# Products multiplied 512 columns at once, with accumulators and the order of products dealt out anew

### What is the reference?

```python
w = weights[subjects]                       # one 128 x 128 matrix for each sample
x = x + einsum('bct,bcd->bdt', x, w)        # x: 128 x 128 x 1024, float32
H = einsum('btd,od->bto', x, W)             # W: 1024 x 1024, shared
xa = einsum('btd,brd->btr', x, A[adapter_idx])        # rank 16
delta = einsum('btr,bor->bto', xa, Bm[adapter_idx]) * scalings[adapter_idx][:, None, None]
out = x + H + delta
```

### What was edited?

Products without rank columns (P6, P7, P3, and the second four of the direct products of each of the first two pairs) are multiplied 512 columns at once into one bank of their accumulator, by `multiply_wide`; P3 of the last pair stays in halves of 256 columns. P3 moves from accumulator b to a and is no longer added to P5, so VectorE forms one more sum, U4 = U2 + P5; P4 moves from a to c. In all Strassen pairs but the last the order of products becomes P1, P2, P6, P7, P4, P5, P3, and of u's blocks C11, C21, C22, C12; the last pair keeps the old orders. The queues of VectorE and ScalarE are reordered to match, and in the last pair VectorE copies the last but one block out before it splits the last piece. The waits and the places in `chain` and in the banks follow from this. ScalarE's reordered queue, the further waits and the places are left out here.

```diff
 PRODUCTS = ["P1", "P2", "P5", "P4", "P6", "P7", "P3"]
 RANKED = 4
 LEFT = {"P1": "A11", "P2": "A12", "P3": "S4", "P4": "A22", "P5": "S1", "P6": "S2", "P7": "S3"}
-ACCUMULATOR = {"P6": "a", "P7": "a", "P4": "a", "P5": "b", "P3": "b", "P1": "c", "P2": "c"}
-ORDER = ["P1", "P2", "P6", "P5", "P7", "P4", "P3"]
+ACCUMULATOR = {"P6": "a", "P7": "a", "P3": "a", "P5": "b", "P1": "c", "P2": "c", "P4": "c"}
+WIDE = ["P6", "P7", "P3"]
+ORDER = ["P1", "P2", "P6", "P7", "P4", "P5", "P3"]
+LAST_ORDER = ["P1", "P2", "P6", "P5", "P7", "P4", "P3"]
...
 D = len(DIRECT)
 PLAIN = len(DIRECT[0])
 FIRST_BLOCKS = ["C11", "C21", "C12", "C22"]
-U_BLOCKS = ["C11", "C22", "C21", "C12"]
+U_BLOCKS = ["C11", "C21", "C22", "C12"]
+LAST_BLOCKS = ["C11", "C22", "C21", "C12"]
 SAMPLE_OF = {"C11": 0, "C12": 0, "C21": 1, "C22": 1}
 HALF_OF = {"C11": 1, "C12": 0, "C21": 1, "C22": 0}
...
+        def acc_wide(n):
+            return acc[n][:, 0, :]
+        def plain_data(g, name):
+            n = DIRECT_ACCUMULATOR[g][name]
+            return by_piece(acc_wide(n)) if name in ("C12", "C22") else acc_data(n)
...
+        def last_piece(c):
+            return acc["ab"[c]][:, 0, 0:PIECE]
...
         def r_mix_bank(s, g):
+            if g >= D:
+                return acc["a"][:, 1, s * P:(s + 1) * P]
             return acc["ca"[s]][:, 0, SPARE:SPARE + P] if g else z_ps[:, s, 0:P]
...
-                to, other, n, p = {"U2": (1, 0, "a", "P6"), "U3": (2, 0, "a", "P7"), "C22": (2, 2, "b", "P5"),
-                                   "C21": (0, 0, "a", "P4"), "C12": (1, 1, "b", "P3")}[name]
+                to, other, n, p = {"U2": (1, 0, "a", "P6"), "U3": (2, 0, "a", "P7"), "U4": (1, 1, "b", "P5"), "C22": (chain_place("C22", g), 2, "b", "P5"),
+                                   "C21": (chain_place("C21", g), 2, "c", "P4"), "C12": (1, 1, "a", "P3")}[name]
...
-                    dve.wait_ge(u2_ready if name == "C12" else u3_ready, turn(g))
-                ready = {"U2": u2_ready, "U3": u3_ready}.get(name) or c_summed[name]
-                nc.vector.tensor_tensor(by_piece(chain[:, to, :]), acc_data(n), by_piece(chain[:, other, :]), ALU.add)\
+                    dve.wait_ge({"U4": u2_ready, "C12": u4_ready}.get(name, u3_ready), turn(g))
+                ready = {"U2": u2_ready, "U3": u3_ready, "U4": u4_ready}.get(name) or c_summed[name]
+                source = by_piece(acc_wide(n)) if p in WIDE else acc_data(n)
+                nc.vector.tensor_tensor(by_piece(chain[:, to, :]), source, by_piece(chain[:, other, :]), ALU.add)\
...
             def save_r_part(g):
-                dve.wait_ge(product_done["P5"], turn(g))
+                p, n = ("P4", "c") if g < PAIRS - 1 else ("P5", "b")
+                dve.wait_ge(product_done[p], turn(g))
                 if g > D:
                     dve.wait_ge(r_summed, turn(g - 1))
-                nc.vector.tensor_copy(r_sum[:, 0, :], acc_rank("b")).then_inc(r_part_saved, 1)
+                nc.vector.tensor_copy(r_sum[:, 0, :], acc_rank(n)).then_inc(r_part_saved, 1)
...
             def pair(g):
                 n = base(g) + AHEAD
-                last = g == PAIRS - 1
                 pair_start(g)
                 split_left(n + 2)
                 sum_chain("U2", g)
                 split_left(n + 3)
+                split_b(0, g)
+                sum_chain("U3", g)
+                split_quads(0, g + 1)
+                split_left(n + 4)
+                sum_chain("C21", g)
                 save_r_part(g)
+                fill_stack(0, g)
+                split_u("C21", g)
+                split_left(n + 5)
+                split_g(g + 1)
+                split_b(1, g)
+                sum_r(g)
+                sum_chain("C22", g)
+                split_r(1, g)
+                split_u("C22", g)
+                sum_chain("U4", g)
+                split_left(n + 6)
+                split_quads(1, g + 1)
+            def last_pair(g):
+                n = base(g) + AHEAD
+                pair_start(g)
+                split_left(n + 2)
+                sum_chain("U2", g)
+                save_r_part(g)
+                sum_chain("U4", g)
                 split_b(0, g)
                 sum_chain("U3", g)
                 sum_chain("C22", g)
-                if not last:
-                    split_quads(0, g + 1)
                 fill_stack(0, g)
-                split_left(n + 4)
-                if last:
-                    split_b(1, g)
+                split_b(1, g)
                 split_u("C22", g)
-                split_left(n + 5)
-                if not last:
-                    split_g(g + 1)
                 sum_r(g)
                 sum_chain("C21", g)
                 split_r(1, g)
                 split_u("C21", g)
-                if last:
-                    sum_piece(0)
-                    fill_stack(1, g)
-                    split_piece(0)
-                    sum_piece(1)
-                    split_piece(1)
-                    copy_last_but_one()
-                else:
-                    split_left(n + 6)
-                    split_quads(1, g + 1)
-                    split_b(1, g)
+                sum_piece(0)
+                fill_stack(1, g)
+                split_piece(0)
+                sum_piece(1)
+                copy_last_but_one()
+                split_piece(1)
...
-            def multiply_last(to, n, p):
+            def multiply_last(n, p):
                 hi, lo = table(p)
                 for b in range(2):
+                    if b:
+                        pe.wait_ge(u4_ready, turn(PAIRS - 1))
+                        pe.wait_ge(c_summed["C22"], turn(PAIRS - 1))
+                        pe.wait_ge(r_part_saved, turn(PAIRS - 1))
                     for k in range(KH):
                         if b and k == 0:
                             mix_r(1, PAIRS - 1)
                         for part, side in ((left_hi, hi), (left_hi, lo), (left_lo, hi)):
-                            done = mm(to[:, b, QUAD:QUAD + PIECE], part[:, n % LEFT_RING, k, :],
-                                      side[:, k, b * PIECE:(b + 1) * PIECE], start=False,
+                            done = mm(last_piece(b), part[:, n % LEFT_RING, k, :], side[:, k, b * PIECE:(b + 1) * PIECE],
+                                      start=k == 0 and part is left_hi and side is hi,
                                       stop=k == KH - 1 and part is left_lo, skip_group_check=True)
                     done.then_inc(product_done[p], 1)
+            def multiply_wide(to, n, p, starts, made=False):
+                hi, lo = table(p)
+                for k in range(KH):
+                    if made and k in [a for a, _ in pieces(p)]:
+                        pe.wait_ge(table_hi[p], parts_up_to(p, k))
+                        pe.wait_ge(table_lo[p], parts_up_to(p, k))
+                    for part, side in ((left_hi, hi), (left_hi, lo), (left_lo, hi)):
+                        done = mm(to, part[:, n % LEFT_RING, k, :], side[:, k, :],
+                                  start=starts and k == 0 and part is left_hi and side is hi,
+                                  stop=k == KH - 1 and part is left_lo, skip_group_check=True)
+                return done
...
                     rank_only(acc["b"], DIRECT_LEFTS[0].index("P1"), 0)
                     rank_only(acc["c"], DIRECT_LEFTS[0].index("P7"), 2)
+                if q >= len(FIRST_LEFTS):
+                    multiply_wide(acc_wide(n), left, right, starts, made=g == 0).then_inc(first_done, 1)
+                    return
                 done = multiply(acc[n], left, slot, right, ranked_from, starts, made=g == 0,
                                 before=(HK, rank_of_first) if (g, q) == (0, 2) else None)
                 if (g, q) == (0, 3):
...
                 if p == "P7":
                     pe.wait_ge(u2_ready, turn(g))
                 if p == "P4":
-                    pe.wait_ge(u3_ready, turn(g))
+                    pe.wait_ge(u_lo_ready["C11"], g + 1)
+                    pe.wait_ge(r_lo_ready[0], g + 1)
                 if p == "P5":
                     if g > D:
-                        pe.wait_ge(c_summed["C12"], turn(g - 1))
+                        pe.wait_ge(u4_ready, turn(g - 1))
+                        pe.wait_ge(c_summed["C22"], turn(g - 1))
+                        pe.wait_ge(r_summed, turn(g - 1))
                     else:
                         pe.wait_ge(u_lo_ready["C22"], g)
                 if p == "P3":
-                    pe.wait_ge(c_summed["C22"], turn(g))
-                    pe.wait_ge(r_part_saved, turn(g))
+                    pe.wait_ge(u3_ready, turn(g))
+                made, starts = g == D, p not in ("P2", "P7")
                 if n == len(seq) - 1:
-                    multiply_last(acc[ACCUMULATOR[p]], n, p)
+                    multiply_last(n, p)
+                elif p in WIDE:
+                    multiply_wide(acc_wide(ACCUMULATOR[p]), n, p, starts, made).then_inc(product_done[p], 1)
                 else:
```

(143 more changed lines are left out.)

24 lines of the change are left out of this document (14 added, 10 removed).

### What did one profiled run look like?

How to read it: one execution, slowest core, us unless ns; L and a number is a source line. 1 busy time by engine, 2 the same in 40 slices (tenths; PEclk the granted TensorE clock), 3 DMA queues, 4 the chain that set the end, 5 groups by cost and what they waited for, 6 DMA issues and landing times.

```text
span 223.8 us, 4656 instructions; the slowest of 8 cores (221.9 to 223.8 us)
## 1 busy us (share of the span) xinstructions
PE 215.0 (96%) x1622; PEld 205.6 (92%) x1622; DVE 159.1 (71%) x246; ACT 113.6 (51%) x214; POOL 108.5 (48%) x100
## 2 busy tenths in 40 slices
PE   7899999999999998999999999999899999999993
PEld 7789999988999998999999998999899999999992
DVE  2566999998997169794789549764879439752772
ACT  4455688563564333761645544471564544460533
POOL 3546866168728308672775446571946364310000
PEclk9999999999999999999999999999999999999998
DMA  6999924861114860077406560369108840432113
GB/s 143 286 310 324 283 70 129 212 226 47 50 47 126 191 199 4 3 211 229 176 0 199 142 245 30 74 179 309 52 1 204 194 190 29 126 119 86 47 47 141
DMA packets 14581, 31.77 MB, mean 142 GB/s; under 512 B 2144, under 2 KB 2400, under 8 KB 14560
## 3 DMA queue, kind: packets, MB, share of 16 engines
q1 hardware_dynamic: 11088, 20.98, 29.4%
q0 software_dynamic: 3328, 10.50, 18.1%
q10 hardware_dynamic: 144, 0.02, 0.1%
HBM read 23.09 MB, written 8.39 MB: 141 GB/s over the span
## 4 chain that ended last, share of the span: by engine, by line
PE 79%; DMA 9%; issue 5%; ACT 3%; DVE 2%; POOL 1%; SPq 0%; DVEq 0%; ACTq 0%
PE acc_a L1080 23%; PE acc_c L1080 21%; PE acc_b L1080 20%; PE z_ps L1211 8%; DMA x_in<-x 4%; DMA a_raw<-a_rows,rows 3%; PE z_ps L1237 3%; ACT b_now L611 2%; DMA ids<-tokens 1%; PE acc_b L1059 1%; DVE chain L828 1%; PE acc_a L1195 1%; PE acc_c L1089 1%; POOL a_raw L410 1%; PE acc_c L1195 1%
## 5 line engine op out<-in xcount | busy, mean ns | idle before, releaser
L1080 PE MATMUL acc_a<-m_lo,left_hi 128*128 128x256 f32 x176 | 35.4, 282 | 0.0
L863 DVE SCALAR_TENSOR_TENSOR b_now<-b_raw,b_now 64x1024 fp32r<-64x1024 f32 x16 | 24.0, 1499 | 10.4 <-ACT b_now L611 10.1
L1080 PE MATMUL acc_c<-m_lo,left_hi 128*128 128x256 f32 x144 | 28.8, 282 | 0.0
L1080 PE MATMUL acc_c<-m_quad,left_hi 128*128 128x256 f32 (+1 forms) x136 | 27.9, 286 | 0.2 <-ACT left_hi L532 0.2
L1080 PE MATMUL acc_c<-m_quad,left_lo 128*128 128x256 f32 (+1 forms) x136 | 27.7, 285 | 0.0
L1080 PE MATMUL acc_b<-m_lo,left_hi 128*128 128x256 f32 x136 | 27.2, 282 | 0.0
L611 ACT ACTIVATE b_now<-b_raw 128x1024 fp32r<-128x1024 f32 x16 | 18.4, 1155 | 17.3 <-PE z_ps L1237 16.6
L1080 PEld LDWEIGHTS acc_a<-m_lo,left_hi 128*128 128x128 f32 x176 | 27.1, 189 | 0.0
L780 DVE TENSOR_TENSOR left_lo<-x_in,left_hi 128x512 fp32r<-128x512 f32 x32 | 23.4, 743 | 4.1 <-ACT left_hi L532 3.4
L532 ACT CAST left_hi<-x_in 128x512 fp32r<-128x512 f32 x32 | 19.4, 621 | 12.4 <-PE acc_a L1080 6.5
L410 POOL DMA_INDIRECT a_raw<-a_rows,rows x16 | 18.3, 1146 | 14.7 <-DVE m_quad L847 8.7
(11 more groups left out here) (132 smaller groups left out, 524.1 us busy)
## 6 DMA issues: line engine op xcount, KB each, us to landing
x_in<-x SPq DMA_DIRECT2D x32, 256.0 KB
out<-z_out SPq DMA_DIRECT2D x27, 256.0 KB, 2.4
m_raw<-wt SPq DMA_DIRECT2D x8, 256.0 KB, 7.3
m_raw<-wt SPq DMA_DIRECT2D x4, 512.0 KB, 10.7
out<-s_sum SPq DMA_DIRECT2D x4, 256.0 KB
a_raw<-a_rows,rows POOLq DMA_INDIRECT x16
g_raw<-w,rows POOLq DMA_INDIRECT x16
b_raw<-b_rows,rows POOLq DMA_INDIRECT x16
```

What stands on the lines that cost most here:

```text
L863: nc.vector.scalar_tensor_tensor(low, b_raw[P // 2:P, s, 0:O], b_raw[P // 2:P, s, O:O + 1], low, ALU.mult, ALU.subtract)\
L1080: done = mm(cols, part[:, n % LEFT_RING, k, :], rhs, start=starts and k == 0 and part is left_hi and side is hi, stop=k == KH - 1 and part ...
```

### What were the times without the change?

| what | value |
|---|---|
| time, median of 3 runs | 226.57 us (225.84 to 234.51) |
| the profiled execution's own time | 227.01 us |
| its span on the slowest core | 223.8 us |
| TensorE matmul busy | 215.0 us, 96%, 1622 matmuls |
| TensorE weight load busy | 205.6 us, 92%, 1622 loads |
| VectorE busy | 159.1 us, 71% |
| ScalarE busy | 113.6 us, 51% |
| GpSimd busy | 108.5 us, 48% |
| granted TensorE clock, mean of each core | 0.993 to 1.000 |
| TensorE waiting for VectorE's sums (line 828) ahead of products into a | 1.8 us in 3 waits, the longest 0.7 |
| VectorE's copy of the last but one block (line 909) at 219.53 us | 0.68 us |
| VectorE busy from 30 to 50 us (first two pairs) | 19.78 of 20 us |
| VectorE busy from 152 to 177 us | 16.84 of 25 us |

### What did the forecast say?

The prediction took TensorE, busy 96% of the span at full granted clock, to bound the kernel. Its terms, -2.0 - 2.5 + 5.5 + 0.6 = +1.6 us, gave 228.0 us, range 225.4 to 230.4.

### What happened to the run time?

New time over old: 1.047, so slower.

The changed kernel takes 238.52 us (median of 5 executions, 235.61 to 259.48) where the kernel before takes 226.57. The ratio is 1.047, with a 95% interval of 1.042 to 1.052: clearly slower; it is smaller than that of the two medians because it is taken over the fast executions alone (235.61, 236.17 and 238.52 us, and all before but the one of 234.51). The execution profiled here took 239.58 us. In all five, cores 0 to 3 are the longer ones (226.2 to 257.0 us each) and cores 4 to 7 lie at 224.5 to 226.3.

A forecast was written before the change was run, and what follows sets the result against it.

The forecast's parts named there:

- 1.1 us in each of five pairs: P7 right behind P6 waits for U2: 1.05 us late plus 0.05 for slow first matmuls, 5.5 us in all.
- strongest way to slower: VectorE still splitting left operands when P6 ends, U2 0.8 us later per pair, near 232 us; over 2% slower: 0.12.
- The wide matmuls: In 25 products, 12 wide matmuls (2.79 us) replace 24 narrow (2.88 us): 0.09 us saved each, 2.0 us counted.
- The old wait of P4 for VectorE's sum U3: P4 moves to another accumulator, ending its waits in three pairs (1.8 us): 2.5 us saved with slow starts, estimated.
- VectorE's copy: At the end, a 0.68 us copy ahead of the last split waits for rank products first: 0.6 us added.

### Why was the prediction wrong?

The prediction was 228.0 us, range 225.4 to 230.4; measured were 238.52. It had the mechanism, and it priced it by one good case. In what follows a signal is the semaphore by which TensorE tells VectorE and ScalarE that a product is done. It comes on time on one die (four cores) and late on the other, in the kernel before as in the changed one.

**The main cause.** P7 was put right behind P6, adds to the accumulator that P6 has just filled, and so waits until VectorE has read P6's result out of it. TensorE idles for that round trip in five pairs. With P7 started anew in another accumulator, and all else of the change left in place, the kernel took 223.77 us, 0.990 of before (0.987 to 0.993); with the dependency it takes 238.52, 1.047 of before. With the old kernel's narrow matmuls and accumulators and only P7 moved behind P6 (VectorE's reading of P7 moved up with it), the time was 245.48 us, and 238.15 at its shortest.

**The step that failed: "1.1 us in each of five pairs".** This was the price of P7's wait for VectorE's sum U2, which reads P6's result. It is right for cores whose signals are timely. There the wait is 0.88 us of idle, and P7 starts 1.03 us after its turn. It was taken from one handover of the old trace, where VectorE began 0.04 us after the end of P6's last matmul. But the time is that of the slowest core, and on one die TensorE's signals come late: in the changed kernel by up to 4.06 us, and P7's waits were up to 3.99, 12.0 us in four pairs on the slowest core against 3.5 on a core of the other die. The old trace showed this, in other pairs of the very core that was read. The timeline of TensorE and VectorE of the kernel before, core 1, and VectorE at the same place on core 4:

```profile
101.72 0.40 PE L1080 MATMUL acc_a<-m_hi,left_lo 128*128 128x256 f32 x2
...
103.34 0.69 DVE L828 TENSOR_TENSOR chain<-acc_a,chain 128x512 f32<-128x512 f32 x1 [1.67 <-PE acc_a L1080]
...
101.54 0.69 DVE L828 TENSOR_TENSOR chain<-acc_a,chain 128x512 f32<-128x512 f32 x1 [0.67 <-PE acc_a L1080]
```

On core 1 P6's last matmul ends at 102.12; VectorE, idle for 1.67 us, begins at 103.34, 1.22 us later. On core 4 that matmul ends at 101.50 and VectorE begins 0.04 us later, as on all of cores 4 to 7. The late start cost nothing, since P5 ran in between. Signals are late all over that die of the old trace: 45 of TensorE's on cores 0 to 3 by more than 0.1 us, by up to 2.6, and none of the 432 on cores 4 to 7. A handover with slack hides its own lateness, so the rows of waits did not show it.

**How the late signals lengthen the wait.** On the slowest core VectorE was still busy with splits of left operands when P6's signal came, in all four pairs whose waits the profile books: U2 began 1.6 to 3.2 us after P6's last row, with no idle time of VectorE before it. The signals of P2 and of the rank matmuls behind it come late to ScalarE (3.5 to 4.1 us ahead of the wait of 3.99); this delays its splits, VectorE's behind them, and U2 behind those. This is the prediction's own strongest way to slower, VectorE behind with its splits, but there it was priced at 0.8 us in a pair and about 232 us, since the late signal that puts VectorE behind was not known. On other cores of that die VectorE was idle and P6's own signal was late, by up to 1.4 us. And after the long idle of 3.99 us the granted clock fell to its lower level (0.68 on average over the next 5.4 us), which the sum had no term for.

**The other terms.** The starts of P6 in successive Strassen pairs, on a core with timely signals, give the time of one pair:

| kernel | us for a pair |
|---|---|
| before (98.5 to 198.7 us, four pairs) | 25.05 |
| changed (99.0 to 200.9) | 25.48 |
| changed, narrow matmuls (99.2 to 202.5) | 25.83 |
| changed, mixing of C12 between P6 and P7 (98.3 to 196.6) | 24.58 |
| changed, P7 in another accumulator (97.8 to 195.2) | 24.35 |
| before, P7 right behind P6 (98.9 to 202.3) | 25.85 |

- The wait: 25.48 - 24.35 = 1.13 us in a pair. Predicted 1.1.
- The wide matmuls: 25.83 - 25.48 = 0.35 in a pair of three products, 0.12 a product, where 0.09 was predicted; the core falls by 2.4 us in all (227.2 to 224.8), predicted 2.0. (The prediction's own rows give 12 x 0.70 / 3 = 2.80 us for a wide product, not 2.79, so 0.08 and 2.0.)
- The old wait of P4 for VectorE's sum U3, which the new order ends: moving P7 alone adds 25.85 - 25.05 = 0.80, so about 1.13 - 0.80 = 0.33 came back, 1.7 us in five pairs. Predicted 2.5, from the core that had most of it (1.8 us in three waits, by the profile; 0.0 to 1.2 on the other seven) and an estimate for slow starts on top.
- VectorE's copy, which in the last pair now stands ahead of the last split: predicted 0.6, and the last matmuls wait 0.62 us, where before they did not wait. TensorE and VectorE of the changed kernel, core 4:

```profile
221.49 0.59 PE L1315 MATMUL acc_b<-u_rest,g_now 128*128 128x256 f32 x3 [0.62 <-DVE u_rest L947]
...
220.32 0.69 DVE L942 COPY z_out<-z_ps 128x512 f32<-128x512 f32 x1 [0.66 <-PE z_ps L1323]
220.93 0.41 DVE L947 TENSOR_TENSOR u_rest<-chain,u_rest 128x256 fp32r<-128x256 f32 x1
```

With the measured terms the sum for a core with timely signals is 5 x 1.13 - 2.4 - 1.7 + 0.6 = +2.2 us, which is what cores 4 to 7 did (222.6 to 224.8); predicted +1.6. The 13.8 us of the slowest core are the same wait, stretched by late signals and followed by a lower clock.

### What carries over to other kernels?

Two products that share an accumulator, with another engine's read between them, needed independent work between them on TensorE here, and more than the round trip of the best case: 0.93 us covered it on one die, not on the other, and another accumulator removed the wait on both. Before pricing a new wait, look at the same handover in every pair and on every core of the old trace, also where it costs nothing now, and take the longest, since the slowest core sets the time. A change of small gain in each matmul (here 2.4 us of 227) is easily lost to the order that it forces.

### What did the runs show of the hardware?

- In the profiled execution of each of the six kernels, one die has none of TensorE's signals late (all 432 stand at most 0.015 us after the row's end, and an idle VectorE starts 0.03 to 0.04 us after it), and the other has 45 to 59 that are over 0.1 us late: up to 2.6 us in the kernel before, 4.1 in the changed one, 3.2 in the one without the wait, there with no loss. Nearly all are those of P2, of the rank matmuls near it and, in most of the kernels, of P6. Which die it is differs between the runs.
- The other direction shows no such delay: from the end of U2 to P7's start it was 0.15 us on core 4 and on core 3 alike.
- What delays the signal stays open; it was not tried. The die with the late signals also lacks about a fifth of its semaphore records in each trace (2295 to 2410 on cores 0 to 3 of the changed kernel, 2951 to 2964 on cores 4 to 7), so that the recording itself may have a part in it; no run here separates the two.
- The Trainium skill, "Perfetto Trace Analysis", section "Tensor Engine Instruction (MATMUL, LD_WEIGHTS)", says that the end of a matmul in the profile is an estimate and that its signal goes out only after PSUM has acknowledged the bytes. The traces agree that the signal is later than the row's end, by 0.012 to 0.015 us at best; how much later it can be, the page does not say, and whether a late signal means a late matmul or a late message the rows cannot tell.
- Two 256-column matmuls took 0.24 us from start to start, one of 512 columns 0.23: nearly all of the time goes by columns.
- After 3.99 us without a matmul the first matmuls still ran at the pace of the upper level of the granted clock (0.23 us apart); then it fell to the lower level, 0.50 (0.42 apart), though TensorE was then busy. The same core's idles of 2.45 and 3.01 us ended in such a fall as well, one of 2.56 us did not.
